# A graph network on one core: layer norms moved into the blocks of the last passes, and an index preparation moved behind the first products

## The edit

The layer norm takes a range of tiles. In the last pass of conv2, `l1` and `l2` it is done in each block for its 7 tiles, with what follows it (scaling, `B`, the split in bf16 parts), and `s_f` is then raised by one for each block; ScalarE's square root stands in the block too. The degrees' roots are made ahead of conv2. The two norms at the end of the kernel still go over all tiles. The preparation of the edge buckets (source tile and lane, cutoff weight with ScalarE's sine) and a memset of `F1` move behind the first feature split, the preparation also behind the root products of conv1.

```diff
         def per_block(kind, beside, last=False):
 
             steps = {"conv1": 7 * 2, "conv2": 2 * 4, "l1": 4, "l2": 0}[kind]
+            if last:
+                steps += {"conv2": NORM_STEPS + 2 + SPLIT_STEPS, "l1": NORM_STEPS + 3, "l2": NORM_STEPS + 1}[kind]
             return (0 if kind != "l1" else 2 if last else 2 + SPLIT_STEPS) + (0 if beside is None else BG_GRP) + steps
...
-            sp.wait_ge(s_h, 1)
+            sp.wait_ge(s_h, BLOCKS)
...
+            def sqrt(a, turn):
+
+                act.wait_ge(s_var, turn)
+                act.activation(a, a, ACT.Sqrt).then_inc(s_sd, 1)
...
+                    if last:
+                        sqrt(var[:, ds(j * BT, BT)], j + (norm_turn(kind) + 1))
+
+            root()
             act.wait_ge(s_arg, 1)
             act.activation(ewT[:, :], ewT[:, :], ACT.Sin, bias=half_pi[:, :], scale=-PI / CUTOFF).then_inc(s_sin, 1)
-            root()
             for p_, par, kind, last, beside, count in PLAN:
                 if count == 1:
                     one_pass(p_, par, kind, last, beside)
...
                 if p_ == 0:
                     root()
-                if last:
-                    sqrt(var)
-                if kind == "conv2":
-                    sqrt(sqd)
+                    sqrt(sqd[:, :], 1)
...
-            n_real = N_EDGES // P
-            st.done(v.tensor_copy(src_i, srcT[:, :]))
-            tile_i = placed.bitcast(I32)
-            st.done(v.tensor_scalar(tile_i, src_i, LOW_BITS, None, ALU.logical_shift_right))
-            st.done(v.tensor_copy(tile_bf, tile_i))
...
-            st.done(v.tensor_scalar(w0, ewT[:, :], CUTOFF, 0.5, ALU.is_lt, ALU.mult))
-            v.tensor_scalar(ewT[:, :], ewT[:, :], CUTOFF, None, ALU.min).then_inc(s_arg, 1)
-            v.wait_ge(s_sin, 1)
-            v.scalar_tensor_tensor(edge3[:, :, 0], ewT[:, :], 1.0, w0, ALU.add, ALU.mult).then_inc(s_idx, 1)
-            v.wait_ge(s_idx, 1)
...
-            v.memset(Fb[1][:, :, :], 1.0)
             st.done(v.tensor_copy(feats(Fb[0]), X[:, :, :]))
             v.sem_inc(s_f, BLOCKS)
...
-            def layernorm(to):
-
-
-
-                st.done(v.tensor_reduce(mean[:, :], TMP[:, :, :], AX, ALU.add))
...
-                v.scalar_tensor_tensor(var[:, :], var[:, :], 1.0 / D, small[:, :], ALU.mult, ALU.add).then_inc(s_var, 1)
-                sqrt_done()
-                st.done(v.reciprocal(var[:, :], var[:, :]))
-                st.done(v.tensor_tensor(var[:, :], var[:, :], fin[:, :], ALU.mult))
-                st.done(v.tensor_tensor(to, TMP[:, :, :], bc(var), ALU.mult))
+            def layernorm(to, tiles, turn):
+                n = BT if tiles is not ALL else TILES
+                bt = lambda t: t[:, tiles].unsqueeze(2).to_broadcast([P, n, D])
+                T, B_, small_, scl_, mean_, var_, fin_ = (t[:, tiles] for t in (TMP, B, small, scl, mean, var, fin))
+                st.done(v.tensor_reduce(mean_, T, AX, ALU.add))
+                st.done(v.tensor_scalar(mean_, mean_, 1.0 / D, None, ALU.mult))
+                st.done(v.tensor_tensor(T, T, bt(mean), ALU.subtract))
...
+                st.done(v.scalar_tensor_tensor(fin_, var_, 2.0 ** 128 * SHRINK ** 2, small_, ALU.is_lt, ALU.max))
+                st.done(v.tensor_tensor(fin_, fin_, scl_, ALU.mult))
+                st.done(v.tensor_scalar(small_, small_, EPS, None, ALU.mult))
+                v.scalar_tensor_tensor(var_, var_, 1.0 / D, small_, ALU.mult, ALU.add).then_inc(s_var, 1)
+                v.wait_ge(s_sd, turn)
+                settle(v, 2)
+                st.done(v.reciprocal(var_, var_))
+                st.done(v.tensor_tensor(var_, var_, fin_, ALU.mult))
+                st.done(v.tensor_tensor(to, T, bt(var), ALU.mult))
...
                     elif kind == "conv2":
                         v.tensor_tensor(TMP[:, tiles, :], jv[:, :, 0:D], B[:, tiles, :], ALU.add).then_inc(s_joinrd, 1)
+                        v.wait_ge(s_joinrd, b + 2)
+                        layernorm(X[:, tiles, :], tiles, j + (norm_turn(kind) + 1))
+                        st.done(v.tensor_tensor(fn[:, tiles, 0:D], X[:, tiles, :], dinv[:, tiles].unsqueeze(2).to_broadcast([P, BT, D]), ALU.mult))
+                        st.done(v.tensor_scalar(B[:, tiles, :], fn[:, tiles, 0:D], A_L1, None, ALU.mult))
+                        if_fits(lambda: split(0, tiles), SPLIT_STEPS)
+                        v.sem_inc(s_f, 1)
...
                         if not last:
                             if_fits(lambda: split(1 - parity, tiles), SPLIT_STEPS)
-                            v.sem_inc(s_f, 1)
+                        else:
+                            st.done(v.tensor_tensor(TMP[:, tiles, :], fn[:, tiles, 0:D], sqd[:, tiles].unsqueeze(2).to_broadcast([P, BT, D]), ALU.mult))
+                            st.done(v.tensor_tensor(TMP[:, tiles, :], TMP[:, tiles, :], X[:, tiles, :], ALU.add))
+                            layernorm(X[:, tiles, :], tiles, j + (norm_turn(kind) + 1))
+                            settle(v, 2)
+                            v.tensor_copy(fn[:, tiles, 0:D], X[:, tiles, :])
+                            st.done(v.tensor_scalar(B[:, tiles, :], X[:, tiles, :], A_L2, None, ALU.mult))
+                        v.sem_inc(s_f, 1)
                     else:
                         v.scalar_tensor_tensor(fn[:, tiles, 0:D], jv[:, :, 0:D], 1.0 - A_L2, B[:, tiles, :], ALU.mult, ALU.add).then_inc(s_joinrd, 1)
+                        v.wait_ge(s_joinrd, b + 2)
                         if not last:
-                            v.wait_ge(s_joinrd, b + 2)
                             v.sem_inc(s_f, 1)
+                        else:
+                            st.done(v.tensor_tensor(TMP[:, tiles, :], fn[:, tiles, 0:D], X[:, tiles, :], ALU.add))
+                            layernorm(X[:, tiles, :], tiles, j + (norm_turn(kind) + 1))
+                            v.tensor_tensor(TMP[:, tiles, :], X[:, tiles, :], mvec[:, tiles].unsqueeze(2).to_broadcast([P, BT, D]), ALU.mult).then_inc(s_h, 1)
...
             if_fits(first_split, SPLIT_STEPS + 1)
             v.sem_inc(s_split, 1)
+            v.memset(Fb[1][:, :, :], 1.0)
             root(0)
+            n_real = N_EDGES // P
+            st.done(v.tensor_copy(src_i, srcT[:, :]))
...
+            st.done(v.tensor_scalar(w0, ewT[:, :], CUTOFF, 0.5, ALU.is_lt, ALU.mult))
+            v.tensor_scalar(ewT[:, :], ewT[:, :], CUTOFF, None, ALU.min).then_inc(s_arg, 1)
+            v.wait_ge(s_sin, 1)
+            v.scalar_tensor_tensor(edge3[:, :, 0], ewT[:, :], 1.0, w0, ALU.add, ALU.mult).then_inc(s_idx, 1)
+            v.wait_ge(s_idx, 1)
+
             for p_, par, kind, last, beside, count in PLAN:
                 if kind == "conv2":
                     if_fits(lambda: split(1, slice(0, TILES)), SPLIT_STEPS)
                     v.sem_inc(s_split, 1)
+                    st.done(v.tensor_scalar(sqd[:, :], deg[:, :], 1.0, None, ALU.add))
+                    st.done(v.reciprocal(dinv[:, :], sqd[:, :]))
+                    v.tensor_scalar(acoef[:, :], dinv[:, :], 1.0 - A_L1, None, ALU.mult).then_inc(s_var, 1)
+                    v.wait_ge(s_sd, 1)
+                    st.done(v.reciprocal(dinv[:, :], sqd[:, :]))
                 if p_ == FIRST_L2:
...
                 if p_ == 0:
 
                     root(1)
                     sum_up()
-                if not last:
-                    continue
-                v.wait_ge(s_joinrd, (p_ + 1) * BLOCKS + 1)
-                if kind == "conv2":
-                    layernorm(X[:, :, :])
-
-                    st.done(v.tensor_scalar(sqd[:, :], deg[:, :], 1.0, None, ALU.add))
-                    st.done(v.reciprocal(dinv[:, :], sqd[:, :]))
-                    v.tensor_scalar(acoef[:, :], dinv[:, :], 1.0 - A_L1, None, ALU.mult).then_inc(s_var, 1)
-                    sqrt_done()
-                    st.done(v.reciprocal(dinv[:, :], sqd[:, :]))
-                    st.done(v.tensor_tensor(feats(fn), X[:, :, :], bc(dinv), ALU.mult))
-                    st.done(v.tensor_scalar(B[:, :, :], feats(fn), A_L1, None, ALU.mult))
-                    if_fits(lambda: split(0, slice(0, TILES)), SPLIT_STEPS)
-                elif kind == "l1":
-                    st.done(v.tensor_tensor(TMP[:, :, :], feats(fn), bc(sqd), ALU.mult))
-                    st.done(v.tensor_tensor(TMP[:, :, :], TMP[:, :, :], X[:, :, :], ALU.add))
-                    layernorm(X[:, :, :])
-                    v.tensor_copy(feats(fn), X[:, :, :])
-                    st.done(v.tensor_scalar(B[:, :, :], X[:, :, :], A_L2, None, ALU.mult))
-                else:
-                    st.done(v.tensor_tensor(TMP[:, :, :], feats(fn), X[:, :, :], ALU.add))
-                    layernorm(X[:, :, :])
-                    v.tensor_tensor(TMP[:, :, :], X[:, :, :], bc(mvec), ALU.mult).then_inc(s_h, 1)
-                    continue
-                v.sem_inc(s_f, BLOCKS)
+                if last:
+                    v.wait_ge(s_joinrd, (p_ + 1) * BLOCKS + 1)
```

(43 more changed lines are left out.)

## What the kernel has to compute

```python
def _layernorm(x, eps=1e-05):
    m = mean(x); v = var(x)                     # over the 48 features of a node
    return (x - m) / sqrt(v + eps)
# L0: out = conv(relu(conv(x)));  conv(x) = segment_sum(x[src], dst) @ w_rel + x @ w_root + b
x = _layernorm(x + L0(x))
# L1: 5 times  h = 0.2 * segment_sum(w * h[row], col) + 0.8 * x    (w from the degrees, with loops)
x = _layernorm(x + L1(x))
# L2: 10 times  f = 0.9 * segment_sum(f[src] * edge_weight, dst) + 0.1 * x
x = _layernorm(x + L2(x))
# L3: gate MLP on edge_attr, cosine cutoff, messages summed at src; then gamma, beta
x = _layernorm(x + L3(x))
```

## Where the time went without the edit

| | us |
|---|---|
| median of three timed executions | 10429.68 (10427.88 to 10432.15) |
| the profiled execution, its time | 10431.26 |
| its span | 10429.5 |
| granted TensorE clock, mean | 0.857 |
| TensorE matmul busy | 8326.1 (80%) |
| VectorE busy | 4394.5 (42%) |
| ScalarE busy | 2422.1 (23%) |
| GpSimd busy | 4760.7 (46%) |
| first matmul of conv1 starts at | 2285.49 |
| first main matmul of the first `l1` pass, of `l2` starts at | 2834.16, 3976.42 |
| store of the third layer norm, for the last stage, issued at | 8181.01 |

### Profiler output for the unedited kernel

One profiled execution on the slowest core, in us unless ns is written; L12 is line 12 of the kernel. 1 busy time (PEld: TensorE's weight loads), 2 busy tenths in 40 slices (PEclk: granted clock), 3 DMA queues, 4 the chain that ended last, 5 costly groups with the idle time before them and its releaser, 6 DMA issues.

```text
span 10429.5 us, 152581 instructions
## 1 busy us (share of the span) xinstructions
PE 8326.1 (80%) x49971; PEld 4286.7 (41%) x49971; DVE 4394.5 (42%) x10073; ACT 2422.1 (23%) x5988; POOL 4760.7 (46%) x3525
## 2 busy tenths in 40 slices
PE   3999999968899997999999999998888455555553
PEld 2444444435455552333333333333323344444443
DVE  5999999965543432000000000000000355555555
ACT  1567889930000001111101110000000111111111
POOL 5988888400000003555445554540000477777774
PEclk7999999978999998999999999999999655555555
DMA  1134345567899998999999999999999533333334
GB/s 32 56 130 186 149 161 214 235 189 261 305 365 366 362 355 301 389 390 390 385 389 389 390 385 388 389 395 410 410 410 410 138 63 62 63 62 63 62 63 41
DMA packets 1499979, 2660.43 MB, mean 255 GB/s; under 512 B 567637, under 2 KB 949749, under 8 KB 1478583
## 3 DMA queue, kind: packets, MB, share of 16 engines
q1 hardware_dynamic: 1380535, 2467.16, 64.6%
q0 software_dynamic: 111680, 114.40, 5.6%
q10 hardware_dynamic: 7536, 76.01, 1.8%
HBM read 2330.11 MB, written 359.04 MB: 258 GB/s over the span
## 4 chain that ended last, share of the span: by engine, by line
SPq 37%; DVE 21%; PE 16%; POOL 16%; issue 8%; DMA 1%; POOLq 0%; ACT 0%; DVEq 0%
SPq L635 28%; POOL slots L770 15%; PE ps L1162 14%; DVE B L1401 12%; SPq L624 8%; DVE F L1399 6%; POOL work L770 1%; PE ps L1172 1%; DMA slots<-W_d 0%; PE ps L1112 0%; DVE ST L1650 0%; DMA slots<-hv_d,JS 0%; DMA slots<-coef_d 0%; SPq L541 0%; PE ps L1107 0%
## 5 line engine op out<-in xcount | busy, mean ns | idle before, releaser
L1162 PE MATMUL ps<-slots,F 128*49 128x448 f32 x13720 | 3197.9, 561 | 321.7 <-DMA slots<-W_d 321.2
L821 POOL DMA_INDIRECT coef_d<-work,IS x1568 | 1518.5, 968 | 3527.9 <-DVE work L1641 3075.7
L770 POOL DMA_INDIRECT slots<-hv_d,JS x1664 | 1623.5, 976 | 1710.4 <-DVE JS L1763 1204.1
L1162 PEld LDWEIGHTS ps<-slots,F 128*49 128x49 f32 x13720 | 1004.9, 127 | 2241.6 <-issue 2216.1
L1073 PE MATMUL ps<-F,B 128*128 128x392 bf16 x7374 | 1655.1, 330 | 23.4 <-ACT B L908 21.6
L770 POOL DMA_INDIRECT slots<-rec_d,slots x160 | 1515.0, 9469 | 232.5 <-PE ps L1057 188.3
L1401 DVE SCALAR_TENSOR_TENSOR B<-side,slots 128x384 bf16<-128x384 bf16 x2458 | 1509.1, 614 | 0.0
L1162 PE MATMUL ps<-slots 128*49 128x448 bf16 x14406 | 1389.0, 354 | 62.7 <-DVEq L1755 41.5
L1248 PE MATMUL ps<-slots 128*128 128x49 f32 x3328 | 758.2, 415 | 776.8 <-DVE slots L1787 776.8
L1650 DVE COPY ST<-ps 49x448 f32<-49x448 f32 x238 | 149.3, 627 | 2423.9 <-PE ps L1162 2416.7
L1248 PEld LDWEIGHTS ps<-slots 128*128 128x128 f32 x3328 | 725.6, 330 | 820.3 <-issue 820.3
(11 more groups left out here) (279 smaller groups left out, 5961.3 us busy)
## 6 DMA issues: line engine op xcount, KB each, us to landing
slots<-W_d SPq DMA_DIRECT2D x980, 1568.0 KB, 18.9
slots<-Cb_d SPq DMA_DIRECT2D x686, 784.0 KB, 6.7
W_d<-slots SPq DMA_DIRECT2D x56, 2744.0 KB, 8.6
Cb_d<-slots SPq DMA_DIRECT2D x56, 1372.0 KB, 12.3
coef_d<-TMP ACTq DMA_DIRECT2D x8, 5355.0 KB, 16.3
slots<-coef_d SPq DMA_DIRECT2D x208, 204.0 KB
work<-ea_d SPq DMA_DIRECT2D x196, 160.0 KB, 15.0
ea_d<-in_edge_attr ACTq DMA_DIRECT2D x25, 1250.0 KB, 6.6
```

What stands on the lines that cost most here:

```text
L770: return g.indirect_dma_start(out=to, out_offset=None, in_=table, in_offset=bass.IndirectOffsetOnAxis(ap=index, axis=0))
L821: g.indirect_dma_start(out=coef_d[:, :], out_offset=bass.IndirectOffsetOnAxis(ap=IS[q][:, c:c + 1], axis=0), in_=CO[:, q, c, :], in_offset ...
L1162: ins = nc.tensor.matmul(part[h][o:o + D1, 0:HALF].rearrange("p (u n) -> p u n", u=UPH), FP[parity][:, m % 3, t, 0:D1] if bf16 else Fb[par ...
```

## Measured

Faster: a run takes 0.7% less time than it did.

The changed kernel takes 10356.95 us (median of 4 executions, 10353.77 to 10360.46) against 10430.78 us (4 executions, 10427.88 to 10432.15) on the same chip: 73.8 us less, ratio 0.993 with a 95% interval of 0.9912 to 0.9947. The profiled execution took 10360.46 us.

A forecast was written before the change was run, and what follows sets the result against it. The prediction held that TensorE stands still for VectorE where the change acts. Gains of 42, 19.5, 17 and 10 us less 18 lost in conv2 make 70 us, giving 10360 us, range 10338 to 10388.

The forecast's parts named there:

- Behind conv2: Between conv2's last pass and the next pass: TensorE's 41.5 us wait falls by about 40, its 2 us slowness goes too.
- the next pass starts right behind the join: After conv2's last block: the next pass needs that block's norm only at its seventh chunk, 12 us in.
- Conv2's own blocks: Inside conv2: VectorE's work per block takes 33 to 34.5 us against a 30.8 us period; six blocks lose 18 us.
- The start: Ahead of conv1: 15.8 us leave the path, but preparation and counts outlast the first block by some 5; gain 10 us.
- From `l1` to `l2`: Between these passes: VectorE's whole-tensor work of 30.5 us shrinks to 11 us exposed, a gain of 19.5 us.
- The third norm: Behind the last `l2` pass: the last stage's input leaves 27.0 us after the read; by block, about 17 us are gained.

## Looking back

### Why the prediction was right in its sum and wrong in three of its terms

The main cause of the 73.8 us is that the layer norms left the path: with the norms by block alone, the preparation left in its old place, the kernel was 66.9 us faster than before; with the preparation moved alone, 7.4 us. The prediction said 10360 us, and 10356.95 came. That the sum is so close is luck: its five terms miss by -5.9, +8.9, -4.0, +2.0 and +0.3 us, which cancel.

- **Behind conv2, 42 us forecast, 36.1 measured.** The prediction let TensorE go on with the next pass at once, and gave it back 2 us of slow clock. The norm of the last block did stay hidden, as forecast: TensorE started 5.8 us before that block was ready and did not wait for it. But it started 5.86 us behind its join, although the profile shows nothing that it waited for. Of a wait of 41.5 us, 35.7 went. The pause also lets the clock fall: the granted clock was 0.88 in the first 15 us of the pass (0.86 before), so the first block's matmuls took 29.65 us against 30.12 before and 28.18 at full clock, and 0.5 us came back instead of 2. The step that failed is "the next pass starts right behind the join". With four looped `l1` passes written out three more such pauses came, and the stretch of the `l1` passes took 1076.0 us instead of 1055.3. A pass's own code alone doesn't bring the pause: the second `l1` pass in the loop and the last three `l2` passes, written out, were entered without one. The pauses stand where TensorE's program leaves one pair of `pe.If` and `pe.Else` branches and enters the next, as each `l1` pass does when it is written out, and an instruction queue moved 2 packets in each. Which part of that boundary costs the time stays open.
  The Trainium skill, "Runtime: NRT & Kernel Launch", section "Instruction fetch mechanics", says that a taken branch to code outside the fetched window makes the engine wait for a fetch. The pauses of 5.4 to 5.9 us between two pairs of branches, with instruction packets in them, agree with that, but no run here separates the jump from the rest.
- **Conv2's own blocks, -18 us forecast, -9.1 measured.** The mechanism held: VectorE's norm, split and two rankings are longer than TensorE's block. With one ranking moved out of each block the joins of conv2 were 30.8 us apart again, 9.2 us less over the pass, and the kernel was 83.8 us faster than before instead of 73.8. The size was off. A block's norm took 6.5 us, not 8 to 10, and norm, read, scaling and split 11.5, with 1.4 of gap behind it, not 14. So six blocks lost 1.5 us each, not 3. A dependent operation of 0.17 us starts 0.20 to 0.30 us after the one before it even in the loop; the prediction had allowed more. Most of it is VectorE's sum: where it holds the block, joins are 32.0 to 32.4 us apart. A smaller part is the clock: the wait of 2.2 to 2.5 us in such a block drops the granted clock to 0.95 over the next one, whose TensorE work is then 31.5 us instead of 29.9, and the joins 32.4 to 32.5 us apart.
- **The start, 10 us forecast, 6 measured.** conv1's main work started 13.2 us earlier, not 15.8, as the memset moved behind the split holds the second root product's read. TensorE then waited 5.5 us at the first join instead of 0.9, as forecast. Not forecast was the slow clock behind that wait: the join took 3.22 us instead of 1.76 and the next block's matmuls 29.28 instead of 28.18, another 2.6 us.
- **From `l1` to `l2`, 19.5 us forecast, 21.5 measured.** The exposed work was 9.0 us, not 11, for the same reason as in conv2.
- **The third norm, 17 us forecast, 17.3 measured.** The gain would be 1.3 us larger but for a load of ScalarE's table that now stands between the last block's variance and its root (1.28 us, in the trace at 8106.60). The Trainium skill, "ScalarE: Activation LUTs", section "What ACT_TABLE_LOAD costs", gives 1283 ns for such a load, and the trace agrees.

### What to carry to other kernels

A per-row operation that stands between two passes belongs in the pass's blocks: only the last block's share can be seen then, and even that not if the next pass needs this block last. Before it is moved, add up the engine's work in one block against the block's period; here two rankings and a norm were 1.5 us too long, and a change of scheduling alone (one ranking of each block moved to later passes) was worth 9 us beyond the 74. Of a wait that is removed count as gain only what lies above a pause that the step to the next stage costs anyway: here 5.4 to 5.9 us where TensorE's program goes from one pair of conditional branches to the next. And count a wait of 2 us or more on TensorE with the slow clock behind it.

### What the runs showed of the hardware that was not expected

- From one pair of `pe.If` and `pe.Else` branches to the next TensorE stands still for 5.4 to 5.9 us between the join and the first matmul, and an instruction queue moves 2 packets of together 0.03 MB. Going round a loop, or straight on into a pass whose code has not run yet, shows no such pause (3016.61 to 3018.30, 6943.29 to 6944.98 us after the change). Before the change the same 2 packets come in the first 8 us behind conv2's last join, but no pause can be seen, as TensorE waits 41.5 us there.
- A wait of 2.2 us in conv2 was enough for the granted clock to be lower in the next block (0.95), while waits of 0.9 us left it at 1.00.
- Once in the `l1` passes of both traces a block is 1.7 us longer with no wait ahead of it, the granted clock 0.94 over it (3512 to 3543 us before, 3202 to 3233 us after). Its place changes from run to run; the cause stays open.
- ScalarE loads its table (1.28 us each) ahead of the root in each block of the last `l2` pass and again ahead of a copy; in conv2's and the last `l1` pass's blocks, with the same two operations, it doesn't.
